# Graph attention on one core: half of adj's rows transposed by VectorE in 32x32 squares, no split matmul

**Trace summary.** How to read it: one execution, slowest core, us unless ns; L and a number is a source line. 1 busy time by engine, 2 the same in 40 slices (tenths; PEclk the granted TensorE clock), 3 DMA queues, 4 the chain that set the end, 5 groups by cost and what they waited for, 6 DMA issues and landing times.

```text
span 700.3 us, 10816 instructions
## 1 busy us (share of the span) xinstructions
PE 683.8 (98%) x3484; PEld 453.2 (65%) x3484; DVE 406.1 (58%) x1385; ACT 610.8 (87%) x557; POOL 489.5 (70%) x725
## 2 busy tenths in 40 slices
PE   4899999999999999999999999999999999999997
PEld 3566667666676666766666666766667666676665
DVE  5556555656565655655556665565655565655563
ACT  4899998999989999799998998889998999989983
POOL 0698757977679666896768966698657986635473
PEclk9999999999999999999999999999999999999999
DMA  8998758878587586875788675985758977657302
GB/s 273 337 336 288 242 169 272 253 238 271 168 274 250 181 301 199 271 250 176 248 259 252 210 232 189 301 276 188 246 173 268 292 226 242 195 192 243 108 0 61
DMA packets 169096, 160.20 MB, mean 229 GB/s; under 512 B 2016, under 2 KB 168144, under 8 KB 168144
## 3 DMA queue, kind: packets, MB, share of 16 engines
q1 hardware_dynamic: 169040, 159.51, 71.4%
HBM read 151.06 MB, written 8.45 MB: 228 GB/s over the span
## 4 chain that ended last, share of the span: by engine, by line
PE 97%; ACT 1%; DMA 1%; DVE 0%; SPq 0%; issue 0%; POOL 0%; POOLq 0%; DVEq 0%
PE yT_ps L514 47%; PE at_ps L500 32%; PE yT_ps L520 4%; PE yT_ps L524 4%; PE yT_ps L522 4%; PE side_ps L542 4%; ACT block L351 1%; DMA x_in<-in_x_dram 1%; PE yT_ps L558 1%; PE at_ps L542 0%; ACT block L394 0%; DVE products L444 0%; POOL xn L326 0%; PE side_ps L533 0%; DVE out_sb L419 0%
## 5 line engine op out<-in xcount | busy, mean ns | idle before, releaser
L514 PE MATMUL yT_ps<-block,xn 128*128 128x512 f32 x768 | 394.3, 596 | 3.0 <-POOL xn L326 3.0
L500 PEld LDWEIGHTS at_ps<-ident,adj_sb 128*128 128x128 f32 x2048 | 254.6, 141 | 220.4 <-issue 197.9
L465 DVE CUSTOM_DVE_ANT_0 block<-at_ps,block 128x512 f32<-128x512 f32 x512 | 339.9, 685 | 71.2 <-PE at_ps L500 59.4
L500 PE MATMUL at_ps<-ident,adj_sb 128*128 128x128 f32 x2048 | 307.8, 273 | 2.4 <-DMA adj_sb<-in_adj_dram 1.4
L351 ACT ACTIVATE block<-f_all 128x2048 f32<-128x2048 f32 x128 | 256.8, 2007 | 46.5 <-PE yT_ps L524 46.5
L394 ACT ACTIVATE block<-block,neg_max 128x2048 f32<-128x2048 f32 x128 | 254.9, 1991 | 16.6 <-DVE neg_max L476 16.6
L326 POOL TENSOR_TENSOR xn<-x_in,z_inv 128x128 f32<-128x128 f32 x128 | 51.2, 400 | 182.4 <-DVE z_inv L438 162.8
L308 POOL TENSOR_TENSOR E_lo<-block,E_hi 128x512 fp32r<-128x512 f32 x128 | 163.8, 1280 | 0.0
L514 PEld LDWEIGHTS yT_ps<-block,xn 128*128 128x128 f32 x768 | 116.7, 192 | 6.0 <-POOL xn L326 3.7
L438 DVE RECIPROCAL z_inv<-z_sum 128x1 f32<-128x1 f32 x128 | 20.9, 164 | 170.4 <-ACT block L394 170.4
L399 ACT CAST E_hi<-block 128x512 fp32r<-128x512 f32 x128 | 79.5, 621 | 4.0
(11 more groups left out here) (35 smaller groups left out, 209.2 us busy)
## 6 DMA issues: line engine op xcount, KB each, us to landing
adj_sb<-in_adj_dram SPq DMA_DIRECT2D x64, 2048.0 KB, 9.1
x_in<-in_x_dram SPq DMA_DIRECT2D x16, 512.0 KB, 5.2
f_all<-f_dram SPq DMA_DIRECT2D x7, 1024.0 KB, 4.8
out_dram<-out_sb SPq DMA_DIRECT2D x7, 1024.0 KB, 9.7
bias_sb<-in_L_gnn_bias_dram SPq DMA_DIRECT2D x2, 512.0 KB, 11.8
out_dram<-out_sb SPq DMA_DIRECT2D x4, 256.0 KB, 2.4
f_dram<-f_rows SPq DMA_DIRECT2D x7, 8.0 KB, 1.3
w_sb<-in_L_gnn_W_dram SPq DMA_DIRECT2D x1, 64.0 KB, 2.0
```

The costliest lines, as they stand in the source:

```text
L465: dve.tensor_tensor_reduce(chunk, at_ps[:, at_bank[at], :], chunk, 1.0, NEG_BIG, ALU.mult, ALU.max, chunk_max[:, n % 2, c:c + 1]).then_inc ...
L500: last = pe.transpose(at_ps[:, at_bank[at], r * P:(r + 1) * P], adj_sb[:, m % UNIT_BUFS, c * PER_CHUNK + r, half * P:(half + 1) * P], iden ...
L514: pe.matmul(yT_ps[:, c, :], xn[:, n % 2, :], block[:, n % BLOCK_BUFS, c * CHUNK:(c + 1) * CHUNK], start=(n == 0), stop=(n == BLOCKS - 1)). ...
```

**Old kernel.**

| | before |
|---|---|
| time, median of 3 runs | 701.4 us (701.31 to 701.51) |
| profiled execution, its own time | 702.45 us |
| its span | 700.3 us |
| granted TensorE clock, mean | 0.997 |
| TensorE busy | 683.8 us (98%) |
| ScalarE busy | 610.8 us (87%) |
| GpSimd busy | 489.5 us (70%) |
| VectorE busy | 406.1 us (58%) |
| DMA moved | 160.20 MB, mean 229 GB/s |

**Computes.**

```python
h = einsum('bnf,fo->bno', input, W)
f1 = h @ a1
f2 = h @ a2
e = f1 + swapaxes(f2, 1, 2)
e = where(e >= 0, e, 0.2 * e)
attention = softmax(adj * e, axis=1)
h_prime = einsum('bij,bjo->bio', attention, h) + bias[None, :, :]
return h_prime + input
```

**Patch.**

- Of each block's 2048 rows of adj, TensorE transposes the first 1024 (8 tiles). The other 1024 are loaded as 32x32 squares, quadrant by quadrant, into the partitions in which a transpose within squares makes the whole transposed tile, and VectorE transposes them in one instruction a block.
- A unit is 512 columns (4 MB: 2 MB in pieces of 2 KB for TensorE, 2 MB in pieces of 512 bytes and in four transfers for VectorE), three of them buffered. Block m of a unit holds every fourth column of the 512, from m on.
- VectorE multiplies in three parts (512, 512, 1024 columns), and makes xn in place of GpSimd.
- All four chunks of a block are multiplied in float32; the float32r parts and their casts are gone.
- TensorE multiplies block k - 2 beside the transposes of block k + 1 (LAG = 2); five block buffers instead of four.
- GpSimd's work on f1, f2 and the bias waits for the block's multiplies; ScalarE issues exp ahead of the next Prelu; x, bias and out move in pieces of 2 KB; f1 is no longer turned by TensorE on its way to DRAM.

```diff
+SQ = 32
+QUADS = 4
...
+UNIT_BUFS = 3
+BLOCK_BUFS = 5
+LAG = 2
...
-BLOCK_BUFS = 4
-UNIT_COLS = 256
-UNIT_BUFS = 4
...
+    PE_CHUNKS = CHUNKS // 2
+    PE_ROWS = PE_CHUNKS * CHUNK
+    PE_TILES = PE_ROWS // P
     PER_CHUNK = CHUNK // P
-    AT_PER_BATCH = BLOCKS * CHUNKS
-    UNITS = N // UNIT_COLS
-    PER_UNIT = UNIT_COLS // P
-    assert UNITS % UNIT_BUFS == 0 and BLOCKS % BLOCK_BUFS == 0
-
-
-    at_bank = [i % AT_BANKS for i in range(AT_PER_BATCH)]
-
-    def chunk_before(i):
-        j = i - 1
-        while at_bank[j % AT_PER_BATCH] != at_bank[i]:
-            j -= 1
-        return j
-
-
-    O_PIECES = [(1 + q // 2, q % 2, "O", q) for q in range(CHUNKS)]
-    F_PIECES = [(10, 1, "F", 0)]
-    PER_BODY = len(O_PIECES) + len(F_PIECES)
-    SPLIT = 1
-    FIRST_SPLIT = CHUNKS - SPLIT
-
-
-
-    DOTS = [(kind, q) for q in range(CHUNKS) for kind in range(2)]
-    FOLDS = 2
-    DOT_STEPS = list(range(len(DOTS)))
-    SUM_STEP = 9
-    COPY_F2_STEP = 10
+    SQ_ROWS = N - PE_ROWS
+    SQUARES = SQ_ROWS // SQ
+    PARTS = PE_CHUNKS + 1
...
-    adj_units = adj.rearrange("b (t p) (u c) -> b u p t c", p=P, c=UNIT_COLS)
+    adj_by_tile = adj.rearrange("b (t p) (s c) -> b s p t c", p=P, c=CHUNK)
+    adj_by_square = adj.rearrange("b (c r) (s q j) -> b s q r c j", r=SQ, q=QUADS, j=P)
+    x_rows = x.rearrange("b (s p m) f -> b p s (m f)", p=P, m=PER_UNIT)
+    out_rows = out.rearrange("b (s p m) f -> b p s (m f)", p=P, m=PER_UNIT)
...
+        adj_pe = sb("adj_pe", [P, UNIT_BUFS, PE_TILES, CHUNK])
+        adj_sq = sb("adj_sq", [P, UNIT_BUFS, SQUARES, P])
+        sq_t = sb("sq_t", [P, SQ_ROWS])
...
+            def load_unit(u):
+                b, s, slot = u // UNITS, u % UNITS, u % UNIT_BUFS
+                consumed = PER_UNIT * (u - UNIT_BUFS + 1)
+                wait(sp, at_made, PE_CHUNKS * consumed)
+                sp.dma_start(adj_pe[:, slot], adj_by_tile[b, s, :, 0:PE_TILES]).then_inc(pe_landed[slot], 16)
+                wait(sp, sq_made, consumed)
+                for q in (0, 2, 1, 3):
+                    sp.dma_start(adj_sq[quad(q), slot], adj_by_square[b, s, q, :, PE_ROWS // SQ:]
+                                 ).then_inc(sq_landed[slot], 16)
...
-            def split(b, n, k):
-
-                pool.tensor_tensor(xn_hi[:, n % 2, :], x_in[:, parity(b), n, :],
-                                   z_inv[:, n % 2, :].broadcast_to([P, F]), ALU.mult).then_inc(xn_hi_done, 1)
-                pool.wait_ge(xn_hi_done, k + 1)
-                pool.wait_ge(xn_done, k + 1)
-                pool.tensor_tensor(xn_lo[:, n % 2, :], xn[:, n % 2, :], xn_hi[:, n % 2, :].bitcast(F32),
-                                   ALU.subtract).then_inc(xn_lo_done, 1)
-                for i in range(SPLIT):
-                    pool.wait_ge(hi_done, SPLIT * k + i + 1)
-                    c = FIRST_SPLIT + i
-                    pool.tensor_tensor(E_lo[:, n % 2, i, :], block[:, n % BLOCK_BUFS, c * CHUNK:(c + 1) * CHUNK],
-                                       E_hi[:, n % 2, i, :].bitcast(F32), ALU.subtract).then_inc(lo_done, 1)
...
+            for k in range(TOTAL):
+                b, n = k // BLOCKS, k % BLOCKS
+                if n in DOT_STEPS and b + 1 < B:
+                    pool.wait_ge(s_done, PARTS * (k + 1))
+                    dot(b + 1, DOT_STEPS.index(n))
+                if n in ADD_STEPS:
+                    pool.wait_ge(s_done, PARTS * (k + 1))
+                    add_bias(b, ADD_STEPS.index(n))
...
+            leaky(0)
+            leaky(1)
+            for k in range(TOTAL):
+                b, n = k // BLOCKS, k % BLOCKS
+                act.wait_ge(max_done, k + 1)
+                E = block[:, k % BLOCK_BUFS, :]
+                act.activation(E, E, ACT.Exp, bias=neg_max[:, k % 4:k % 4 + 1], scale=1.0,
+                               accum_out=z_sum[:, k % 4:k % 4 + 1]).then_inc(exp_done, 1)
+                if n == 2 and b > 0:
+                    copy_yT(b - 1, 2)
+                    copy_yT(b - 1, 3)
+                if k + 2 < TOTAL:
+                    leaky(k + 2)
+                if n == 1 and b > 0:
+                    copy_yT(b - 1, 0)
+                    copy_yT(b - 1, 1)
+            copy_yT(B - 1, 0)
+            copy_yT(B - 1, 1)
...
+            def multiply(k, part):
+
+                if part < PE_CHUNKS:
+                    dve.wait_ge(at_made, PE_CHUNKS * k + part + 1)
+                    at, where = at_ps[:, (PE_CHUNKS * k + part) % AT_BANKS, :], cols(part)
+                else:
+                    dve.wait_ge(sq_made, k + 1)
+                    at, where = sq_t[:], slice(PE_ROWS, N)
+                rows = block[:, k % BLOCK_BUFS, where]
+                dve.tensor_tensor_reduce(rows, at, rows, 1.0, NEG_BIG, ALU.mult, ALU.max,
+                                         part_max[:, k % 4, part:part + 1]).then_inc(s_done, 1)
+
+            def transpose_squares(k):
+                u, m = k // PER_UNIT, k % PER_UNIT
+                slot = u % UNIT_BUFS
+                if m == 0:
+                    dve.wait_ge(sq_landed[slot], 16 * QUADS * (u // UNIT_BUFS + 1))
+                square = adj_sq[:, slot].rearrange("p c (a m) -> p m c a", m=PER_UNIT)
+                dve.transpose(sq_t[:].rearrange("p (c a) -> p c a", a=SQ), square[:, m]).then_inc(sq_made, 1)
+
+            def normalise(k):
+                b, n = k // BLOCKS, k % BLOCKS
+                dve.wait_ge(exp_done, k + 1)
+                dve.reciprocal(z_inv[:, k % 4:k % 4 + 1], z_sum[:, k % 4:k % 4 + 1]).then_inc(inv_done, 1)
+                dve.wait_ge(inv_done, k + 1)
+                wait(dve, mm_done, CHUNKS * (k - LAG))
+                dve.tensor_scalar(xn[:, k % (LAG + 1), :], x_in[:, b % 2, n, :], z_inv[:, k % 4:k % 4 + 1], None,
+                                  ALU.mult).then_inc(xn_done, 1)
...
+            transpose_squares(0)
+            for k in range(TOTAL):
+                b, n = k // BLOCKS, k % BLOCKS
+                dve.wait_ge(leaky_done, k + 1)
+                for part in range(PE_CHUNKS):
+                    multiply(k, part)
+                if k > 0:
+                    normalise(k - 1)
+                if n in SUM_STEPS and b + 1 < B:
+                    sum_dots(b + 1, SUM_STEPS.index(n))
+                if n in RESIDUAL_STEPS and b > 0:
+                    add_residual(b - 1, RESIDUAL_STEPS.index(n), side_ps[:])
+                multiply(k, PE_CHUNKS)
+                dve.wait_ge(s_done, PARTS * (k + 1))
+                dve.tensor_reduce(neg_max[:, k % 4:k % 4 + 1], part_max[:, k % 4, :], AX_X, ALU.max, negate=True
+                                  ).then_inc(max_done, 1)
+                if k + 1 < TOTAL:
+                    transpose_squares(k + 1)
...
+            def transpose_chunk(k, c):
+                u, m = k // PER_UNIT, k % PER_UNIT
+                slot, at = u % UNIT_BUFS, PE_CHUNKS * k + c
+                if m == 0 and c == 0:
+                    pe.wait_ge(pe_landed[slot], 16 * (u // UNIT_BUFS + 1))
+
+                before = at - AT_BANKS
+                wait(pe, s_done, PARTS * (before // PE_CHUNKS) + before % PE_CHUNKS + 1 if before >= 0 else 0)
                 for r in range(PER_CHUNK):
-                    last = pe.transpose(at_ps[:, at_bank[at], r * P:(r + 1) * P],
-                                        adj_sb[:, m % UNIT_BUFS, c * PER_CHUNK + r, half * P:(half + 1) * P],
-                                        ident[:])
-                last.then_inc(adj_transposed, 1)
-
-            def multiply_chunk(b, n, c):
-
-                count = BLOCKS * b + n
+                    tile = adj_pe[:, slot, c * PER_CHUNK + r, :].rearrange("p (i m) -> p m i", m=PER_UNIT)
+                    last = pe.transpose(at_ps[:, at % AT_BANKS, r * P:(r + 1) * P], tile[:, m], ident[:])
+                last.then_inc(at_made, 1)
...
-                pe.wait_ge(xn_hi_done, count + 1)
-                pe.wait_ge(hi_done, SPLIT * count + i + 1)
-                pe.matmul(yT_ps[:, c, :], xn_hi[:, n % 2, :], E_hi[:, n % 2, i, :], start=(n == 0), stop=False)
-                pe.wait_ge(xn_lo_done, count + 1)
-                pe.matmul(yT_ps[:, c, :], xn_lo[:, n % 2, :], E_hi[:, n % 2, i, :], start=False, stop=False)
-                pe.wait_ge(lo_done, SPLIT * count + i + 1)
-                pe.matmul(yT_ps[:, c, :], xn_hi[:, n % 2, :], E_lo[:, n % 2, i, :], start=False,
-                          stop=(n == BLOCKS - 1)).then_inc(mm_done, 1)
...
+                pe.matmul(yT_ps[:, c, :], xn[:, k % (LAG + 1), :], block[:, k % BLOCK_BUFS, cols(c)],
+                          start=(n == 0), stop=(n == BLOCKS - 1)).then_inc(mm_done, 1)
...
+            for k in range(TOTAL + LAG):
+                j = k - LAG
+                if k + 1 < TOTAL:
+                    transpose_chunk(k + 1, 0)
+                if j >= 0:
+                    multiply_chunk(j, 0)
+                    multiply_chunk(j, 1)
+                if k + 1 < TOTAL:
```

(236 more changed lines are left out.)

194 lines of the change are left out of this document (44 added, 150 removed).

**Effect.** The kernel now needs 2.2% more time.

The kernel after takes 717.35 us (715.84 to 718.95) against 701.45 us before: 1.0224 times the time before, 95% interval 1.0196 to 1.0251. Its profiled span is 717.2 us, the mean granted TensorE clock 0.969. The clock stood at its lower level of 1.2 GHz from 21.3 to 34.9 us, after TensorE had been mostly idle, and for 3.4 to 6.8 us about once a batch. It does not explain the result: the execution with the highest clock of the four (0.981) took 718.2 us and the one with the lowest (0.964) 716.5.

A forecast was written before the change was run, and what follows sets the result against it. TensorE set the end before; after, three engines near 4.5 us a block would share the limit. 701 - 91 (TensorE's relief) + 6 (meshing) + 7 (start) = 623 us, 8 in 10 between 602 and 672.

The forecast's parts named there:

- TensorE's relief: TensorE's block: two transpose groups fewer (-0.87 us), a full matmul for the split (+0.16), 5.25 to 4.54 us, -91 us in all.
- the product with W: On TensorE: two passes a block at 0.11 us each, 0.22 us a block.
- VectorE's term: VectorE's block: 4.3 to 4.5 us, with the 1024-column multiply and square transpose at 1.15 to 1.2 us each.
- The rest of VectorE's sum: VectorE besides the transpose: 1024-column multiply 1.15 to 1.2 us, two 512-column multiplies 1.22, reciprocal, xn and maximum 0.5, residuals and sums 0.25.
- The strongest case for slower: VectorE's square transpose, reading every fourth element, costs twice the estimate: 5.6 us a block, kernel about 745 us; slower 0.07.
- The DMA worry: DMA queue: if a 512-byte piece into 32 partitions costs as much as 1 KB, it needs some 650 us, stretching the range upward.
- The start: Before the first block can end: the first unit is 4 MB instead of 2, about 7 us more.
- Meshing: Across TensorE, ScalarE and VectorE: three engines near 4.5 us won't mesh perfectly, 0.05 us a block added, 6 us.

**Why the prediction was wrong.**

The forecast was 623 us, 8 in 10 between 602 and 672, and 0.91 for faster; the kernel took 717.35, 2.2% more than the 701.45 before.

- **TensorE's relief was read rightly.** The forecast took 0.71 us off TensorE's 5.25 us a block and came to 4.54. With VectorE's transpose reading neighbouring columns and its rows loaded in 2 KB pieces by one transfer, the kernel took 641.5 us, at 4.72 us a block in the mean and 4.37 in quiet ones (without the product with W, for which the forecast had 0.22 of its 4.54). The relief was there; the kernel after could not use it.
- **The step that failed is VectorE's term.** The forecast put the 1024-column square transpose at 1.15 to 1.2 us, by the rate of a multiply and of a sum, and VectorE at 4.3 to 4.5 us a block. The transpose took 2.15 us, and VectorE needed 5.0 us in a quiet block and 5.3 in the mean, just what TensorE had needed before. This is the main cause of the outcome: with nothing changed but the transpose's read, made dense, it fell to 1.23 us and the kernel from 717.4 to 663.5 us. So the dense price was right within 0.1 us. The rest of VectorE's sum was right too: with the dense read a block takes 4.08 us, and residuals and sums add 0.25 in the mean, 4.33 against the 4.27 to 4.37 to which the forecast's terms add up. The missing 0.92 us is the read at a stride of 16 bytes, on all 128 blocks. The Trainium skill, "SBUF — State Buffer", section "Door 1: The DMA port swizzle (why `[64,N]` ≈ `[32,N]`)", tells of 16-byte lines in SBUF and of a penalty for each access that goes to a new one. The traces agree with that rule, 2153 ns against 1234, since here every float32 read lies in a line of its own; but only these two strides ran, so that the lines are the reason is not shown.
- **The strongest case for slower named the right mechanism at too low a chance.** It said that the read of every fourth element might cost twice the estimate, that VectorE would need 5.6 us and the kernel 745; the cost was 1.8 times, 5.3 us and 717. It was the one large term without a row, and slower got 0.07.
- **The DMA worry was real, but it was the second limit.** The forecast asked whether a 512-byte piece into 32 partitions costs as much as 1 KB and put the queue at some 650 us then. So it was: such a packet took 46.1 ns in the mean, one of 1 KB before had taken 50.9, and the queue worked 648 us (90.3% of 717.2). It cost the kernel after little: with VectorE's rows in 2 KB pieces by one transfer and nothing else changed it took 710.7 us, and 5.2 of the 8.7 us gained between the profiled executions were the earlier start. It did hold the kernel up once VectorE was fast: with the transpose made cheap, by a dense read or by transposing half, the kernel stopped at 659 to 663 us with the queue at 99%. From the 659.2 us with half a transpose, pieces of 512 bytes in transfers that each write all 128 partitions brought it down to 643.7 us, and one transfer in pieces of 2 KB to 641.4. So 15.5 us go with the four transfers into 32 partitions each (the order in which the rows are read changed with them and was not tried by itself), and 2.3 with the size of the pieces. The same page and section of the Trainium skill states that bandwidth goes by how many of 16 ports the partitions of a transfer reach, and that 32 partitions of a quadrant reach eight; the runs agree, with 46.0 ns against 32.4 for a 512-byte packet.
- **The start was mis-sized.** The forecast gave 7 us for the 4 MB of the first unit; the first maximum came 10.7 us later (28.9 against 18.2 us). 5.2 us of that went when the pieces were big and the transfers wide.
- **Meshing was mis-sized.** The forecast allowed 0.05 us a block. With the dense read and the 2 KB pieces the mean block is 0.18 us above the 4.54 forecast for TensorE. By that run's trace some 0.05 of it are TensorE's own transposes: four take 0.47 us in place of 0.44, twice a block. Some 0.04 are the product with W, 1.13 us four times a batch against 0.22 us a block forecast, and 0.11 are the 14.6 us in which TensorE waits for ScalarE's copies of yT and VectorE's residuals. These are readings of one trace; none was tried by itself.

The account from the forecast to the result: 623 forecast; 641.5 measured with the dense read and the 2 KB pieces (18: in the blocks 17, from meshing, the product with W and TensorE's transposes; the start 2.5 shorter than forecast and the tail 2.8 longer than before); 663.5 with the quadrant transfers of 512-byte pieces put back (22, start included); 717.4 with the strided read put back as well (54).

**What to carry to other kernels.**

When work moves to another engine, the sum stands or falls with the price of the one instruction that no row shows. Price it with its access pattern, not only its column count, and give the case in which it costs twice a chance that fits its being unmeasured. Then ask which limit comes next: here VectorE, busy for 94% of the span, hid a queue that would have stopped the kernel 20 us short of TensorE's pace. And a queue's share says little by itself: at 99% of the span the kernel lost time to it in two batches of eight.

**What the runs showed of the hardware.**

- A float32 square transpose on VectorE over 128x1024 takes 1234 ns from neighbouring elements, much like a multiply (1234) of that size, and 2153 ns when each element lies 16 bytes from the last. The Trainium skill, "Vector Engine (DVE) Microarchitecture Reference", section "3.8 The reshape front-end and per-opcode configuration", states one element a cycle and lane for this transpose; the dense row agrees with that in kind, being no slower than the multiply, and the strided row does not.
- The dense transpose was steady (1232 to 1245 ns); the strided one ranged from 1977 to 2360 ns in one run.
- TensorE's weight loads for the transposes took 205 ns in the mean (195 at least) in the kernel after, which reads every fourth column, against 141 (137 at least) before, for 128x128 float32. Four of its transposes went from 0.44 to 0.47 us. The stride is what changed on these loads; no run made it dense again, so it is the likely cause and not a shown one.

```profile
L404 PEld LDWEIGHTS at_ps<-ident,adj_pe x1024: 195/208/231, 14.3 to 697.2; 128*128 128x128 f32 x171
```

- 180,560 packets took 99.1% of the queue over 657.7 us when half of adj went into 32 partitions at a time and 81.8% over 641.9 us when each transfer wrote all 128: 57.7 and 46.5 ns a packet in the mean. For the 512-byte packets alone it was 46.0 and 32.4 ns, for those of 2 KB in the same two runs 96.1 and 90.4.
